# Adjacency tiles converted to 16 bits by the transfer, two tiles in each, and a bias for empty rows

**Profile.** One profiled execution on the slowest core, in us unless ns is written; L12 is line 12 of the kernel. 1 busy time (PEld: TensorE's weight loads), 2 busy tenths in 40 slices (PEclk: granted clock), 3 DMA queues, 4 the chain that ended last, 5 costly groups with the idle time before them and its releaser, 6 DMA issues.

```text
span 210.9 us, 2895 instructions
## 1 busy us (share of the span) xinstructions
PE 151.6 (72%) x844; PEld 85.5 (41%) x844; DVE 172.0 (82%) x547; ACT 110.5 (52%) x385; POOL 16.2 (8%) x28
## 2 busy tenths in 40 slices
PE   0195910119999999999999999999998858707000
PEld 0185810014656565744444744444743315305000
DVE  0999999669999977559999989999989799625763
ACT  2055593489950000429495339494493952773470
POOL 1343400000000000400000200000200002000000
PEclk9999995555999999999999999999999999985555
DMA  5799999998999999999999999999999993000101
GB/s 187 239 414 423 430 423 401 427 421 298 418 426 426 419 419 423 423 418 421 423 423 418 418 423 423 419 421 421 423 418 418 415 401 162 0 0 5 50 0 56
DMA packets 11236, 71.66 MB, mean 340 GB/s; under 512 B 1488, under 2 KB 1872, under 8 KB 3152
## 3 DMA queue, kind: packets, MB, share of 16 engines
q1 hardware_dynamic: 11216, 71.44, 82.6%
HBM read 69.34 MB, written 2.10 MB: 339 GB/s over the span
## 4 chain that ended last, share of the span: by engine, by line
PE 41%; DVE 36%; ACT 16%; issue 4%; DMA 2%; DVEq 0%; ACTq 0%
PE acc_wide L1122 19%; PE acc_pair L1122 15%; DVE masks L856 10%; DVE raw L700 5%; DVE masks L693 3%; ACT y L564 3%; PE misc L1143 3%; DVE masks L720 2%; DMA xs<-in_x_dram 2%; ACT E L512 2%; ACT L564 2%; DVE xs L385 2%; PE Z L607 2%; ACT E L535 2%; DVE raw L751 2%
## 5 line engine op out<-in xcount | busy, mean ns | idle before, releaser
L856 DVE TENSOR_SCALAR masks<-raw,w_bf 128x1024 bf16<-128x1024 int32 (+1 forms) x160 | 96.6, 659 | 9.7 <-PE acc_pair L1122 5.1
L1122 PE MATMUL acc_wide<-masks,split 128*128 128x512 bf16 x256 | 60.1, 388 | 4.3 <-DVE masks L856 4.3
L1122 PE MATMUL acc_pair<-masks,split 128*128 128x512 bf16 x256 | 57.0, 379 | 4.6 <-DVE masks L856 4.6
L1122 PEld LDWEIGHTS acc_pair<-masks,split 128*128 128x128 f16 x256 | 24.3, 98 | 35.4 <-DVE masks L856 6.0
L1122 PEld LDWEIGHTS acc_wide<-masks,split 128*128 128x128 f16 x256 | 25.4, 104 | 31.9 <-issue 6.5
L535 ACT ACTIVATE E<-Z,s_nrden 128x128 f32<-128x128 f32 x28 | 8.3, 396 | 20.5 <-DVE s_nrden L397 20.5
L607 PE MATMUL Z<-wa,accS 128*128 128x128 f32 x64 | 9.3, 298 | 7.6 <-ACT accS L521 7.6
L512 ACT ACTIVATE E<-y 128x127 f32<-128x127 f32 x44 | 13.1, 318 | 0.8 <-DVE y L414 0.5
L607 PEld LDWEIGHTS Z<-wa,accS 128*128 128x128 f32 x64 | 8.7, 208 | 8.9 <-ACT accS L521 8.1
L1027 ACT ACTIVATE hmean<-misc 128x1 f32<-128x1 f32 x1 | 0.2, 171 | 22.3 <-PE misc L1143 22.3
L1143 PEld LDWEIGHTS misc<-inv_n,H 128*128 128x128 f32 x64 | 10.1, 200 | 2.5 <-issue 0.3
(11 more groups left out here) (151 smaller groups left out, 181.5 us busy)
## 6 DMA issues: line engine op xcount, KB each, us to landing
raw<-in_adj_t_dram SPq DMA_DIRECT2D x63, 1024.0 KB, 16.9
xs<-in_x_dram SPq DMA_DIRECT2D x4, 512.0 KB, 5.2
out_dram<-xs SPq DMA_DIRECT2D x3, 512.0 KB, 22.9
raw<-in_adj_t_dram SPq DMA_DIRECT2D x2, 512.0 KB, 25.8
out_dram<-xs SPq DMA_DIRECT2D x1, 256.0 KB, 2.0
out_dram<-xs SPq DMA_DIRECT2D x2, 128.0 KB, 2.0
wa<-in_w_att_dram SPq DMA_DIRECT2D x1, 64.0 KB, 4.4
masks<-in_w_gcn_dram SPq DMA_DIRECT2D x1, 63.0 KB
```

The lines of the kernel that those rows point to most:

```text
L856: ins = eng.tensor_scalar(out=mask[:, m, h, j, :], in0=rawv[:, s, h, j, :], scalar1=0.0, scalar2=w_bf[:, b:b + 1], op0=ALU.is_gt, op1=ALU. ...
L1122: ins = nc.tensor.matmul(banks[h], part[:, b, :], m, start=(part is hi and b == 0), stop=(part is lo and b == NB - 1))
```

**Starting point.**

- median of 3 runs: 212.51 us (211.8 to 212.63)
- profiled execution, its time: 212.82 us
- profiled execution, its span: 210.9 us
- VectorE busy: 172.0 us, 82% of the span
- TensorE matmul busy: 151.6 us, 72%
- ScalarE busy: 110.5 us, 52%
- GpSimd busy: 16.2 us, 8%
- moved by transfers: 71.66 MB, mean 340 GB/s
- mean granted TensorE clock: 0.898 of full speed

**Task.**

```python
h = h_in @ W_att                                   # 4096 x 128
e = h @ a_att[:F_] + (h @ a_att[F_:]).T
att = jnp.where(adj > 0, e, MASK_FILL)             # adj: 4096 x 4096 int32
att = jax.nn.softmax(att, axis=1)
h_prime = att @ h
emb = proj(jax.nn.elu(h_prime), c)
out = expmap0(jax.nn.sigmoid(logmap0(emb, c)), c)
return x + out
```

**Modification.** The tiles are loaded by GpSimd's queue with int32 source and bf16 destination, so 30 slots of half the size lie in the same memory; 18 are free from the start. One transfer takes two neighbouring tiles and signals one semaphore; only the last two tiles come separately, the last in two halves as before. The loads are issued between GpSimd's squares of z. The flags and their matmuls are gone: the evacuation adds to every accumulator a bias of 2^-83 times the mean of H, which matters only where a row's sum is zero, with the exponent's shift raised from 0 to 60. GpSimd no longer adds result rows; VectorE does all of them.

```diff
-SLOTS = 15
+SLOTS = 30
+FREE_SLOTS = 18
...
-SHIFT = 0.0
-RANGE_LIMIT = 65.0
+SHIFT = 60.0
+RANGE_LIMIT = 100.0
+EMPTY_WEIGHT = 2.0 ** -83
 SPLIT_SCALE = 512.0
-NEVER_SUM = 1e28
...
-        raw = sb("raw", [P, SLOTS, TILE], i32)
+        wide_raw = sb("wide_raw", [P, SLOTS // 2, TILE], i32)
+        raw = wide_raw[:, :, :].rearrange("p s n -> p (s n)").bitcast(bf16).rearrange("p (s n) -> p s n", n=TILE)
...
-            for s in range(SLOTS - 6):
-                load(s, s)
-            eng.wait_ge(tp_done, QN)
-            eng.wait_ge(roots_ready, 1)
-            for s in range(SLOTS - 6, SLOTS - 2):
-                load(s, s)
-            eng.wait_ge(sqH_done, QN)
-            for s in range(SLOTS - 2, SLOTS):
-                load(s, s)
-            for tile in range(SLOTS, TILES):
-                s = tile % SLOTS
-                eng.wait_ge(masked, tile - SLOTS + 1)
-                if tile < TILES - 1:
-                    load(tile, s)
-                else:
-                    for h in range(2):
-                        eng.dma_start(raw[:, s, h * HT:(h + 1) * HT], halves[tile, h]).then_inc(last_in[h], 16)
...
-                    eng.activation(accS[:, I], acc_src[:, I], ACT.Copy).then_inc(tail_acc, 1)
-                    if lean:
-                        eng.activation(flags(n, h), acc_src[0:1, I], ACT.Relu, scale=-NEVER_SUM,
-                                       bias=1.0).then_inc(tail_flag, 1)
+                    if extra:
+                        ins = eng.activation(accS[:, I], acc_src[:, I], ACT.Copy)
+                    else:
+
+                        ins = eng.activation(accS[:, I], acc_src[:, I], ACT.Identity, bias=empty_sum[:, 0:1])
+                    ins.then_inc(tail_acc, 1)
...
-            def empty_rows(h):
-                blocks = halves_of[h]
-                eng.wait_ge(tail_flag, c * 2 + (extra * 2 + h + 1))
-                for q, b in enumerate(blocks):
-                    for i in range(3):
-                        ins = nc.tensor.matmul(Z_block(n, b), flags(n, h)[:, q * P:(q + 1) * P], mean_parts[:, i, :],
-                                               start=False, stop=(b == blocks[-1] and i == 2))
...
+            def load(tile):
+
+                s = tile % SLOTS
+                if tile < TILES - 2:
+                    eng.dma_start(raw[:, s:s + 2, :],
+                                  adj_t[tile:tile + 2].rearrange("t p n -> p t n")).then_inc(raw_in[s // 2], 16)
+                elif tile < TILES - 1:
+                    eng.dma_start(raw[:, s, :], adj_t[tile]).then_inc(raw_in[s // 2], 16)
+                else:
+                    for h in range(2):
+                        eng.dma_start(raw[:, s, h * HT:(h + 1) * HT], halves[tile, h]).then_inc(last_in[h], 16)
...
-            eng.memset(inv_n[:, :], 1.0 / N).then_inc(const_done, 1)
+            eng.memset(inv_n[:, :], EMPTY_WEIGHT / N).then_inc(const_done, 1)
+            eng.wait_ge(x_in[1], 16)
+            load(0)
             for u in range(QN):
                 B = slice(u * QB, (u + 1) * QB)
                 eng.wait_ge(z_done, u + 1)
                 eng.tensor_tensor(sqz[:, B, :], z[:, B, :], z[:, B, :], op=ALU.mult).then_inc(sqz_done, 1)
-
-
-
-            eng.wait_ge(wT_mm, 1)
-            eng.memset(wa[:, 0:1], 0.0).then_inc(zero_done, 1)
-            eng.memset(wa[0:1, 1:P], 0.0).then_inc(zero_done, 1)
-            eng.wait_ge(zero_done, 3)
-            eng.memset(wa[0:1, 0:1], 1.0).then_inc(const_done, 1)
-
-
-            eng.wait_ge(mrow_copied, 1)
-            for i in range(3):
-                if i > 0:
-                    eng.tensor_tensor(mean_rest[:, i, :], mean_rest[:, i - 1, :], mean_parts[:, i - 1, :],
-                                      op=ALU.subtract).then_inc(mrow_done, 1)
-                    eng.wait_ge(mrow_done, 2 * i)
-                eng.tensor_copy(mean_parts[:, i, :], mean_rest[:, i, :]).then_inc(mrow_done, 1)
-                if i < 2:
-                    eng.wait_ge(mrow_done, 2 * i + 1)
-
-
-            for c in range(WIDE_N):
-                tail_pool_rows(eng, WIDE_B, c * WIDE_B, c)
+                load(2 * u + 2)
+                if u == 0:
+                    eng.wait_ge(wT_mm, 1)
+                    eng.memset(wa[:, 0:1], 0.0).then_inc(zero_done, 1)
+                    eng.memset(wa[0:1, 1:P], 0.0).then_inc(zero_done, 1)
+                    eng.wait_ge(zero_done, 3)
+                    eng.memset(wa[0:1, 0:1], 1.0).then_inc(const_done, 1)
+            eng.wait_ge(tp_done, QN)
+            eng.wait_ge(roots_ready, 1)
+            for tile in range(FREE_SLOTS, FREE_SLOTS + 8, 2):
+                load(tile)
+            eng.wait_ge(sqH_done, QN)
+            for tile in range(FREE_SLOTS + 8, SLOTS, 2):
+                load(tile)
+            for tile in range(SLOTS, TILES - 2, 2):
+                eng.wait_ge(masked, tile - SLOTS + 2)
+                load(tile)
+            for tile in (TILES - 2, TILES - 1):
+                eng.wait_ge(masked, tile - SLOTS + 1)
+                load(tile)
...
-                    eng.wait_ge(raw_in[s], loads)
+                    eng.wait_ge(raw_in[s // 2], loads)
...
-            eng.activation(hmean[:, :], misc[:, 300:301], ACT.Copy).then_inc(hmean_done, 1)
-            eng.wait_ge(mrow_mm, 1)
-            eng.activation(mean_rest[:, 0, :], misc[0:1, 384:384 + P], ACT.Copy).then_inc(mrow_copied, 1)
+            eng.activation(empty_sum[:, :], misc[:, 300:301], ACT.Copy).then_inc(hmean_done, 1)
+            eng.wait_ge(hmean_done, 1)
```

More of the change, by code:

```diff
@@ L64 @@
 A = {n: i + 1 for i, n in enumerate(
-    ["e0", "e1", "q0", "ln1", "exp1", "ln_w", "sig0", "sig1", "ssq0", "ln2", "exp2", "exp_n", "scaled"])}
+    ["e0", "e1", "q0", "ln1", "exp1", "ln_w", "sig0", "sig1", "ssq0", "ln2", "exp2", "exp_n"])}
 NV, NA = len(V), len(A)
@@ L118, in raw_f32 @@
         def raw_f32(first, slots):
[L119 to L124, removed]
+            return wide_raw[:, first:first + slots, :].rearrange("p s n -> p (s n)").bitcast(f32)
+        z = raw_f32(FREE_SLOTS // 2, 2).rearrange("p (b d) -> p b d", d=D)
+        sqz = raw_f32(FREE_SLOTS // 2 + 2, 2).rearrange("p (b d) -> p b d", d=D)
+        sqH = raw_f32(FREE_SLOTS // 2 + 4, 2).rearrange("p (b d) -> p b d", d=D)
         zT = split[:, :, :, :].rearrange("p a b d -> p (a b d)").bitcast(f32).rearrange("p (b d) -> p b d", d=D)
@@ L131, in build @@
         sq, sig = E, y
-        mean_rest = y[0:1, 0:3, :]
-        empty = sb("empty", [1, WIDE_B * P], bf16)
         ident = sb("ident", [P, P], f32)
@@ L143, in build @@
         inv_n = sb("inv_n", [P, 1], f32)
-        hmean = sb("hmean", [P, 1], f32)
-        mean_parts = sb("mean_parts", [1, 3, P], bf16)
+        empty_sum = sb("empty_sum", [P, 1], f32)
         stats = prep(NB * 6).rearrange("p (b n) -> p b n", n=6)
@@ L167, in build @@
         sp_s = sb("sp_s", [P, 2, WIDE_B], f32)
-        rawG = raw[:, 0, 0:HT]
+        rawG = wide_raw[:, 0, 0:HT]
         eG = raw_f32(1, 1)[:, 0:HT].rearrange("p (j i) -> p j i", j=2)
@@ L176, in build @@
         hG = mixG[:, 3 * HALF:3 * HALF + D]
-        sG = raw_f32(SLOTS - 8, 8).rearrange("p (b j) -> p b j", b=SLIM_B)
+        sG = raw_f32(SLOTS // 2 - 8, 8).rearrange("p (b j) -> p b j", b=SLIM_B)
         tG = sb("tG", [P, 2], f32)
@@ L195, in build @@
         x_in = [sem(f"x_in{g}") for g in range(XG)]
-        raw_in = [sem(f"raw_in{s}") for s in range(SLOTS)]
+        raw_in = [sem(f"raw_in{s}") for s in range(SLOTS // 2)]
         last_in = [sem(f"last_in{h}") for h in range(2)]
@@ L239, in build @@
         hmean_done = sem("hmean_done")
-        mrow_mm = sem("mrow_mm")
-        mrow_copied = sem("mrow_copied")
-        mrow_done = sem("mrow_done")
         tail_dve = sem("tail_dve")
@@ L246, in build @@
         tail_mm = sem("tail_mm")
-        tail_flag = sem("tail_flag")
-        tail_pool = sem("tail_pool")
         elu_part = sem("elu_part")
@@ L280, in _ @@
             load_x(3)
-            def load(tile, s):
-                eng.dma_start(raw[:, s, :], adj_t[tile]).then_inc(raw_in[s], 16)
             def store(chunk, first, blocks, step="o1"):
                 eng.wait_ge(tail_dve, NV * chunk + V[step])
-                if chunk < WIDE_N:
-                    eng.wait_ge(tail_pool, chunk + 1)
                 B = slice(first, first + blocks)
                 eng.dma_start(out_blocks[:, B, :], xs[:, B, :]).then_inc(stored, 16)
-            for s in range(SLOTS - 6):
-                load(s, s)
-            eng.wait_ge(tp_done, QN)
-            eng.wait_ge(roots_ready, 1)
-            for s in range(SLOTS - 6, SLOTS - 2):
-                load(s, s)
-            eng.wait_ge(sqH_done, QN)
-            for s in range(SLOTS - 2, SLOTS):
-                load(s, s)
-            for tile in range(SLOTS, TILES):
-                s = tile % SLOTS
-                eng.wait_ge(masked, tile - SLOTS + 1)
-                if tile < TILES - 1:
-                    load(tile, s)
-                else:
```

(42 more changed lines are left out.)

**Forecast.** VectorE's masks lagging behind the transfers were taken to bound the end; with the tail starting at about 175 instead of 180.0 us and 31 us staying, span falls from 210.9 to about 205, time from 212.5 to 206 us, range 198 to 220.

**Effect.** Change in run time: -2.9%.

The kernel went from 212.25 us (median of 4 runs, 211.8 to 212.63) to 206.04 us (205.92 to 206.33): ratio 0.971, 95% interval 0.9685 to 0.9735, so 6.2 us less. The profiled execution took 205.92 us, its span fell from 210.9 to 203.8 us.

A forecast was written before the change was run, and what follows sets the result against it.

The forecast's parts named there:

- 175 us: Start of the next to last chunk's tail on ScalarE after the change, forecast at about 175 instead of 180.0 us.
- VectorE's lag: Masks stand in the chain until 179.65 us, 4 us after the data; cheaper masks, 96.6 to some 73 us, end this.
- the fixed part of a mask: About 0.25 us of each VectorE mask (759 ns for 1024 columns, 508 for 512) is fixed; 16-bit input halves the rest.
- the 31 us from there to the end stay: From the start of the next to last chunk's tail on ScalarE to the kernel's end, 31 us remain unchanged.
- all 5 us of the earlier tail: Next to last chunk's tail on ScalarE starts at about 175 instead of 180.0 us, because VectorE no longer lags.
- The stream: Adjacency transfers, 67.1 MB at 421 GB/s or 159 us, keep their rate and end near 176 us as before.
- The start 2 us later: The adjacency loads start some 2 us later, since GpSimd has to issue them between its squares.
- No dip, as thirty tiles fit where fifteen did: The stream's one dip, to 298 GB/s, disappears because twice as many tiles fit.
- The way to slower: Converting transfers or GpSimd's issuing miss 421 GB/s; at 380, adjacency takes 17 us more, about 222 us; slower overall 0.29.

**Why the prediction was right, and which of its reasons failed.**

The time, 206.04 us against a forecast of 206, came out as said; of the reasons behind it about half held, and that it fits so closely is luck. What the forecast left out (the bias, 3.9 us) and what it took too high (cheap masks, 5 us forecast, 3.3 measured alone) or passed over (a loss of some 1.7 us by pairs) nearly cancel. Its sum is off too: 175 us and the 31 that stay are a span of 206, not 205, and with the 1.6 us that its figures have between span and time some 207.5.

The main cause is two cuts of work of about equal size, on different engines. Cheaper masks put alone into the kernel before, by letting them read 16-bit values from the int32 slots (so that what is masked is not the adjacency), took it from 213.03 to 209.78 us. The bias for empty rows put alone into it took it from 213.03 to 209.16. Both together, with the old loads, took it from 212.53 to 204.73, a ratio of 0.9643 where the whole change had 0.971. In the kernel before the chain that ends last is TensorE's alone from 47 to 128 us, and there the extra matmuls for empty rows, 1.44 us in each wide chunk, delay all that follows; after that VectorE's masks take turns in it with the tails on ScalarE, and the masks are what became cheaper. Each cut shortens its own stage, so they add up: at the third chunk's copy 2.77 and 2.46 us alone, 5.49 together. Behind them stands the stream: with both cuts and the old loads, transfers carry the chain for 27.4 us, up to 171.3.

- VectorE's lag: held in kind. The forecast kept the fixed part of a mask, some 0.25 us, and halved what grows with the columns, which comes to 508 and 383 ns; measured were 482 and 347. The halving was right, the fixed part read too high: the averages of before, 759 and 508 ns, hold three masks stretched by 1.0 us beside GpSimd's additions. In stretches without such a mask they are 751 and 476, so 275 ns for 512 columns and 201 fixed; after the change 135 and 212. The Trainium skill, on its page "VectorE: DVE Perf Modes", section "Mode 4×_2P — both tricks at once", has four 16-bit elements in a cycle and a clock of 0.96 GHz, by estimate 3.84 columns in a nanosecond; 512 columns in 135 ns are 3.79, so this trace agrees.
- The step that failed: "the 31 us from there to the end stay", and, ahead of it, all 5 us of the earlier tail put down to VectorE. The prediction gave the bias nothing. Put alone into the kernel before it was worth 3.9 us, in the spans 2.9 ahead of the fourth chunk's tail (177.15 instead of 180.04) and 0.8 behind it (30.05 us left instead of 30.86).
- The stream: the rate held, with a median of 215 GB/s written, which is 430 GB/s read, against 421. It stopped near 170.9 us, not 176 as forecast; in the kernel before, where the forecast had read 176, it was 174.7. The start 2 us later did not come either: the first load was issued at 6.6 us, before the change at 7.5. The early end was not turned into time, because VectorE still lagged by 2.7 us (the masks ahead of the fourth chunk's tail ended at 173.64): it had waited for pairs, 5.7 us in five waits.
- GpSimd's result rows on VectorE, which the forecast gave nothing, cost next to nothing by the traces: VectorE adds eight blocks of rows in 2.18 us, where it added four in 1.14 and lost 1.0 on the mask beside GpSimd's four. No run moved them alone.
- "No dip, as thirty tiles fit where fifteen did": the dip went, but with single tiles fifteen deep the changed kernel took 205.77 us and thirty deep 204.92, so that this depth is worth about a microsecond. Fourteen deep in pairs took 211.84; by an estimate the stream then pauses for some 5.7 us around the first masks, which no run shows by itself.
- Two tiles in each transfer, which the prediction passed over, is a loss: with one tile in each the changed kernel took 204.92 us, a ratio of 0.9628 against 0.971.
- The way to slower, transfers that don't hold their rate or a GpSimd that can't issue them, did not come: the issues took 0.76 us on average, and the transfers' share stays at nine tenths or more from 10 us to the end of the stream.

On balance the converting transfers bring the cheap masks, and no further gain is clear of the noise: with single tiles the changed kernel stood at 0.9628 of before, cheap masks and bias with the old int32 loads at 0.9643, and the pairs cost some 1.7 us.

**What to carry to other kernels.**

Where two engines limit in turn, as here, a cut on either moves the end, and the cuts add up until a third limit is reached: price every part of a change in the stage in which its engine sets the pace, small matmuls too. A forecast can hit for half of its reasons; running the parts alone shows it. A mean can hide a few stretched instructions: look at the longest before splitting it into a fixed and a growing part. Where a consumer is waiting at the end of a stream, give each tile its own transfer and semaphore as long as issuing is hidden.

**What the runs showed of the hardware.**

Transfers that convert int32 to bf16 read as fast as plain ones, a median of 430 GB/s against 421. GpSimd's issue of a pair took 713 to 1166 ns, of a single tile 530 to 1145. The Trainium skill, on its page "SBUF — State Buffer", section "Who interferes with whom", warns that VectorE in a two-port mode locks GpSimd out of a shared port pair and so starves the transfers that GpSimd issues. Here an issue was at most 0.45 us longer than the shortest of a pair, and the stream, many tiles ahead, shows no gap: of the sixteen pairs issued beside masks two took 1.16 us, both before 53 us, and fourteen 0.71. The other way round it cost more: three times in the kernel before a mask took 1.0 us longer than the others while GpSimd added result rows in 1.30 to 1.57 us; after the change, without these additions, the longest mask took 593 ns.
